# Neighbourhood attention with routed experts: spread opened with the upper half, last four chunks gated singly, VectorE adding the last three sequences

## What was changed

The upper halves of groups 0 and 1 of the spread are issued as soon as `p_hi` is there, ahead of the wait for `p_lo`. Chunks 12 and 13 are gated singly, like 14 and 15, and their rows are sent one iteration earlier. VectorE makes the additions of the second sequence of chunk 14 and of both sequences of chunk 15, after its products; GpSimd leaves them out.

```diff
--- before.py
+++ after.py
@@ -62,10 +62,14 @@
 GROUP = {r: g for g, r in ROWS.items()}
 
 
-GATED = [(c, c + 1) for c in range(0, NC - 2, 2)] + [(NC - 2,), (NC - 1,)]
+ALONE = NC - 4
+GATED = [(c, c + 1) for c in range(0, ALONE, 2)] + [(c,) for c in range(ALONE, NC)]
 GATE_OF = {c: i for i, cs in enumerate(GATED) for c in cs}
 ENDS_WITH = {cs[-1]: i for i, cs in enumerate(GATED)}
 GTILES = 2 * TPC
+
+
+POOL_ADDS = {c: (0, 1) for c in range(NC)} | {NC - 2: (0,), NC - 1: ()}
 
 
 def view(t, parts, offset, *dims, part0=0):
@@ -278,6 +282,7 @@
         s_px = sem("s_px")
         s_pv = sem("s_pv")
         s_add = sem("s_add")
+        s_add_dve = sem("s_add_dve")
         s_proj = sem("s_proj")
         s_res = sem("s_res")
         s_g = sem("s_g")
@@ -392,6 +397,20 @@
             for c in GATED[i]:
                 eng.wait_ge(s_scat[c % 4], ROUTES * (c // 4 + 1))
 
+        def add_step(eng, c, b, i, semaphore, done):
+
+            if i == 2:
+                eng.wait_ge(semaphore, done + 2)
+            to, other, n = STEPS[i]
+            into, more = (view(pv, C, CT * j + L * b, [CT, n], [1, L]) for j in (to, other))
+            return eng.tensor_tensor(into, into, more, ALU.add)
+
+        def added_by_pool(c, b):
+            return ADDS * sum((d, e) <= (c, b) for d in range(NC) for e in POOL_ADDS[d])
+
+        def added_by_dve(c, b):
+            return ADDS * sum((d, e) <= (c, b) for d in range(NC) for e in range(CB) if e not in POOL_ADDS[d])
+
         def tiles_of(i):
             return TPC * len(GATED[i])
 
@@ -413,7 +432,8 @@
         SLS = 6
         ROUTES = 16 * TOP * TPC
         ACT_HI = (1, 2)
-        ADDS = 3 * CB
+        STEPS = ((0, 4, 4), (8, 10, 2), (0, 2, 2))
+        ADDS = len(STEPS)
         SUMS = (0, 1, 8, 9, 12)
         SMS = 5
         LN_FIRST = 4 * TPC
@@ -638,13 +658,10 @@
 
             def add_up(c):
 
-                for b in range(CB):
+                for b in POOL_ADDS[c]:
                     pool.wait_ge(s_pv, NG * c + SPB * (b + 1))
-                    for i, (to, other, n) in enumerate(((0, 4, 4), (8, 10, 2), (0, 2, 2))):
-                        if i == 2:
-                            pool.wait_ge(s_add, ADDS * c + 3 * b + 2)
-                        into, more = (view(pv, C, CT * j + L * b, [CT, n], [1, L]) for j in (to, other))
-                        G.tensor_tensor(into, into, more, ALU.add).then_inc(s_add, 1)
+                    for i in range(ADDS):
+                        add_step(pool, c, b, i, s_add, added_by_pool(c, b) - ADDS).then_inc(s_add, 1)
 
             def last_products(c, par):
 
@@ -662,9 +679,9 @@
                     add_up(c)
                 if inside(2):
                     last_products(c + 2, par)
-                if inside(-3) and c - 3 < NC - 2:
+                if inside(-3) and c - 3 < ALONE:
                     send(c - 3)
-                if inside(-2) and c - 2 >= NC - 2:
+                if inside(-2) and c - 2 >= ALONE:
                     send(c - 2)
 
             over_chunks(attention)
@@ -788,25 +805,38 @@
                 ins.then_inc(s_score, 1)
 
             def spread(c, between):
-                pe.wait_ge(s_hi, c + 1)
-                pe.wait_ge(s_sc, SMS * c + SMS)
-                for g in range(NG):
+
+                def half(g, part, first):
+                    for j0, nj, b in ((0, JA, 4), (JA, JB, 5)):
+                        dst = bank[b + 2 * (g % 2)][:, 0:nj * JS].rearrange("p (j n) -> p j n", j=nj)[:, :, 0:SUB]
+                        ins = nc.tensor.matmul(dst, head_expand[:, ROWS[g], :], part[:, j0:j0 + nj, :],
+                                               start=first, stop=not first)
+                    return ins
+
+                def upper_half(g):
                     wait(pe, s_pv, NG * c + g - 1)
                     if g == 1:
                         wait(pe, s_res, c)
-                    for j0, nj, b in ((0, JA, 4), (JA, JB, 5)):
-                        dst = bank[b + 2 * (g % 2)][:, 0:nj * JS].rearrange("p (j n) -> p j n", j=nj)[:, :, 0:SUB]
-                        lhsT = head_expand[:, ROWS[g], :]
-                        nc.tensor.matmul(dst, lhsT, p_hi[:, j0:j0 + nj, :], start=True, stop=False)
-                        ins = nc.tensor.matmul(dst, lhsT, p_lo[:, j0:j0 + nj, :], start=False, stop=True)
-                    ins.then_inc(s_px, 1)
+                    half(g, p_hi, True)
+
+                pe.wait_ge(s_hi, c + 1)
+                for g in range(2):
+                    upper_half(g)
+                pe.wait_ge(s_sc, SMS * c + SMS)
+                for g in range(NG):
+                    if g > 1:
+                        upper_half(g)
+                    half(g, p_lo, False).then_inc(s_px, 1)
                     between(g)
 
             def project(c):
 
                 pe.wait_ge(s_pv, NG * c + NG)
                 for b in range(CB):
-                    pe.wait_ge(s_add, ADDS * c + 3 * b + 3)
+                    if b in POOL_ADDS[c]:
+                        pe.wait_ge(s_add, added_by_pool(c, b))
+                    else:
+                        pe.wait_ge(s_add_dve, added_by_dve(c, b))
                     for t in range(2 * b, 2 * b + 2):
                         dst = bank[6][0:TT, C * t:C * t + C]
                         for j in SUMS:
@@ -1366,6 +1396,13 @@
                                     view(v[par], C, LP * b + SUB * t, [1, KS], [1, SUB]), ALU.mult).then_inc(s_pv, 1)
                     between(g)
 
+            def add_up(c):
+                for b in range(CB):
+                    if b not in POOL_ADDS[c]:
+                        dve.wait_ge(s_pv, NG * c + SPB * (b + 1))
+                        for i in range(ADDS):
+                            add_step(dve, c, b, i, s_add_dve, added_by_dve(c, b) - ADDS).then_inc(s_add_dve, 1)
+
             def residual_stats(c):
                 dve.wait_ge(s_res, c + 1)
                 for t in range(TPC):
@@ -1491,6 +1528,7 @@
 
                 if inside(0):
                     weigh(c, par, slots_between)
+                    add_up(c)
                 elif c - 2 in ENDS_WITH:
                     for i in range(6):
                         slot_step(ENDS_WITH[c - 2], i)
```

## What the kernel has to compute

```python
x: (32, 256, 64)                       # 32 sequences
h = _L0_tok_ref(x, ...)                # 5 taps, relu, batch norm -> (32, 252, 128)
h = h + _L0_attn_ref(_layernorm(h), ...)
h = h + _L0_ffn_ref(_layernorm(h), ...)

# _L0_attn_ref: 16 heads of 8, each token looks at 13 neighbours
qkv = (x @ qkv_w + qkv_b).reshape(B, L, 3, H, hd).transpose(2, 0, 3, 1, 4)
attn = jnp.einsum('bhld,bhlkd->bhlk', q, k_win) + rpb[:, rpb_idx][None]
attn = jax.nn.softmax(attn, axis=-1)
out = jnp.einsum('bhlk,bhlkd->bhld', attn, v_win)
return out.transpose(0, 2, 1, 3).reshape(B, L, C) @ proj_w + proj_b

# _L0_ffn_ref: 8 experts of 512, the 2 most probable of each token
probs = jax.nn.softmax(xf @ Wg + bg, axis=-1)
_, top_idx = jax.lax.top_k(probs, 2)
out = sum over experts e of comb[:, e:e + 1] * (gelu(xf @ W1[e] + b1[e]) @ W2[e] + b2[e])
```

## Baseline

| | before |
|---|---|
| time, median of 3 (range) | 831.29 us (829.17 to 833.82) |
| the profiled execution: its own time | 831.94 us |
| its span | 830.2 us |
| granted TensorE clock, mean | 0.881 |
| busy: PE / DVE / ACT / POOL | 633.5 / 635.9 / 414.7 / 539.1 us |
| L800 and L801, the spread's upper and lower matmuls, 256 each | 96.9 and 93.8 us |
| L647, GpSimd's additions, 96 | 153.4 us, mean 1618 ns |
| L635, the rows' indirect DMAs, 96 | 95.3 us, mean 992 ns |
| L1365, the products with the values, 128 | 125.9 us, mean 1007 ns |
| first and last of GpSimd's additions in the trace | 120.72 and 501.11 us |
| median landing of the padding rows' stores | 4.7 us (SyncE), 5.1 us (ScalarE) |

### Profiler output for the unedited kernel

How to read it: one execution, slowest core, us unless ns; L and a number is a source line. 1 busy time by engine, 2 the same in 40 slices (tenths; PEclk the granted TensorE clock), 3 DMA queues, 4 the chain that set the end, 5 groups by cost and what they waited for, 6 DMA issues and landing times.

```text
span 830.2 us, 17245 instructions
## 1 busy us (share of the span) xinstructions
PE 633.5 (76%) x5057; PEld 417.5 (50%) x5058; DVE 635.9 (77%) x1284; ACT 414.7 (50%) x924; POOL 539.1 (65%) x520
## 2 busy tenths in 40 slices
PE   7965568889888889888889873049999999999000
PEld 3543125546535555445555443027877878787000
DVE  4657578898988988988899784238888888888265
ACT  3467435434555344555432333037777777777243
POOL 6468514556967878886887877716777777777200
PEclk9987579999989999998999997569999999999655
DMA  6444100000000000000000151522333333331597
GB/s 188 130 137 152 52 0 1 1 1 3 25 26 27 24 14 17 26 27 26 20 17 17 48 217 39 129 72 80 94 89 87 86 90 93 81 91 36 130 263 205
DMA packets 79301, 59.43 MB, mean 72 GB/s; under 512 B 8638, under 2 KB 73767, under 8 KB 78736
## 3 DMA queue, kind: packets, MB, share of 16 engines
q1 hardware_dynamic: 66800, 41.15, 17.7%
q0 software_dynamic: 10848, 16.81, 6.9%
q10 hardware_dynamic: 1600, 0.81, 0.4%
HBM read 31.80 MB, written 28.30 MB: 72 GB/s over the span
## 4 chain that ended last, share of the span: by engine, by line
PE 45%; DVE 22%; issue 11%; POOL 7%; ACT 7%; SPq 5%; DMA 3%; DVEq 0%; POOLq 0%; ACTq 0%
DVE qk L1326 8%; PE banks L800 5%; DVE chan L1365 5%; PE banks L801 5%; POOL slots L635 4%; PE banks L784 3%; PE banks L917 3%; PE banks L933 3%; PE banks L931 3%; PE banks L918 3%; PE banks L919 3%; PE banks L935 3%; PE banks L755 2%; POOL results L677 2%; SPq L528 2%
## 5 line engine op out<-in xcount | busy, mean ns | idle before, releaser
L647 POOL TENSOR_TENSOR chan<-chan 128x504 f32<-128x504 f32 (+1 forms) x96 | 153.4, 1618 | 83.2 <-DVE chan L1365 80.6
L677 POOL DMA_INDIRECT results<-pool_mem,ids x147 | 154.6, 1052 | 77.2 <-issue 47.0
L1365 DVE TENSOR_TENSOR chan<-banks,v 128x819 f32<-128x819 f32 x128 | 125.9, 1007 | 34.5 <-PE banks L801 32.0
L800 PE MATMUL banks<-p_hi,head_expand 128*128 128x504 f16 (+1 forms) x256 | 96.9, 379 | 55.1 <-issue 47.4
L635 POOL DMA_INDIRECT slots<-xrow,idx x96 | 95.3, 992 | 29.3 <-issue 25.6
L1186 ACT ACTIVATE chan<-banks,cols 128x384 f32<-128x384 f32 x196 | 103.8, 581 | 18.7 <-PE banks L919 7.9
L1589 DVE SCALAR_TENSOR_TENSOR chan<-chan 128x384 f16<-128x384 f32 x196 | 105.2, 557 | 4.5 <-ACT chan L1193 1.0
L1326 DVE TENSOR_TENSOR qk<-banks,k 128x2772 f32<-128x2772 f32 x32 | 97.0, 3035 | 8.1 <-ACT q_copy L1089 8.1
L931 PE MATMUL banks<-qk,chan 128*128 x588 | 102.5, 219 | 0.9 <-DVE chan L1589 0.8
L933 PE MATMUL banks<-qk,chan 128*128 x588 | 102.2, 219 | 0.0
L935 PE MATMUL banks<-qk,chan 128*128 x588 | 102.0, 219 | 0.0
(11 more groups left out here) (217 smaller groups left out, 1418.9 us busy)
## 6 DMA issues: line engine op xcount, KB each, us to landing
pool_mem<-slots SPq DMA_DIRECT2D x49, 198.0 KB
qk<-results SPq DMA_DIRECT2D x32, 252.0 KB
pool_mem<-in_L_ffn_W_dram SPq DMA_DIRECT2D x16, 256.0 KB, 3.0
w_halves<-pool_mem SPq DMA_DIRECT2D x32, 128.0 KB, 2.1
out_dram<-tokens SPq DMA_DIRECT2D x16, 252.0 KB
qk<-in_x_dram SPq DMA_DIRECT2D x15, 256.0 KB, 3.2
qk<-w_halves SPq DMA_DIRECT2D x1, 3072.0 KB, 11.7
results<-pool_mem,ids POOLq DMA_INDIRECT x147
```

The source lines that it names most:

```text
L647: G.tensor_tensor(into, into, more, ALU.add).then_inc(s_add, 1)
L677: pool.indirect_dma_start(out=results, out_offset=bass.IndirectOffsetOnAxis(ap=ids[(u - 2) % 4][:, k:k + 1], axis=0), in_=ys[u % 2][:, k, ...
L800: nc.tensor.matmul(dst, lhsT, p_hi[:, j0:j0 + nj, :], start=True, stop=False)
L1365: V.tensor_tensor(view(pv, C, SUB * g, [CT, KS], [1, SUB]), by_key(4 + 2 * (g % 2)), view(v[par], C, LP * b + SUB * t, [1, KS], [1, SUB]), ...
```

## A guess before measuring

Two stretches were taken to set the time: the attention's chunk loop and the tail in which GpSimd sends the last rows. Gains of 13 and 9 us, less 3 us, make 19 us: 812 us, range 802 to 822 us.

## On the chip

Faster: a run takes 2.7% less time than it did.

The kernel with the change takes 809.55 us (median; 808.08 to 810.44), beside 832.09 us before. The ratio is 0.9731 with a 95% interval of 0.9697 to 0.9764: faster by 2.7%. The span of the profiled execution went from 830.2 to 808.7 us.

The account below looks back on a forecast made before the run.

Parts of the forecast that it names:

- The loop's term: Chunk loop: early upper halves leave each chunk's path, counted as 0.8 us for each of 16 chunks, 13 us gained.
- the 2.90 us it halved: Chunk loop: TensorE's spread, from p_lo to the next projection; about half, at most 1.4 us, leaves the path.
- the cap that the forecast named: Chunk loop: GpSimd idles only 1.95 us before its additions, less in some chunks, which limits the gain.
- The tail's term: Tail: chunk 12 sent during chunk 14, only 13 to 15 remain; sending ends 12 us earlier, 9 us gained.
- The step that the padding rows end last: Tail: padding rows' stores fill the DMA engines until about 536.4 us and end last, so 9 us rather than 12.
- The costs, 3 us: Chunk 12's separate gating, some 3 us, and VectorE's additions, 2 us a sequence, mostly fall into waits; 3 us taken off.
- The feared other side: GpSimd's pace takes all the loop's gain, gating and additions lie fully on the path: 833 us; no chance of its own.
- The 11 us it put on the path: In the other side's case: gating and additions, about 11 us, fully on the path against the tail's 9 us.

## Afterwards

### Why the prediction was right, and where its terms were off

The forecast was 812 us (802 to 822) as the sum of three terms: 13 us less in the chunk loop, 9 us less in the tail, 3 us more for the added work. The time is 809.55 us. The direction, the places and the sum held; the terms did not all hold. That the sum came out 2.5 us from the time is in part luck: the tail fell 3.7 us short, the loop gave more and the costs were less than forecast, and 2.5 us more came from the expert blocks, which the change does not touch.

**The main cause** is that the spread, the matmuls that copy the probabilities to channels, opens with the upper halves of its first two groups while TensorE still waits for `p_lo`, the lower halves. With that part alone the kernel took 815.6 us instead of 833.4 us, and the loop, from the first addition to the last chunk's products, 359.9 us instead of 375.5 us. That is most of the whole change's gain.

**The loop's term, 13 us, came to 15.6 us, and its mechanism was half of the story.** The forecast was that four of the first eight matmuls leave the path behind `p_lo`, 1.0 to 1.4 us per chunk, capped by GpSimd to 0.8 us. A kernel that issues them early, throws the result away and makes them again took 823.2 us instead of 833.2 us, its loop 367.3 us. So about half of the gain (8.2 of 15.6 us) comes with nothing removed from the path; a kernel with the same order of matmuls, but none early, took 832.3 us beside 832.9 us. What the early matmuls do besides is keep the clock: before, TensorE waited 2.5 us idle ahead of the spread in chunks without gating, and behind 3 of 5 such waits the granted clock dropped to 0.50 (1.2 GHz) for the first groups; with four matmuls in the wait it stayed at 1.00 behind all 5. The Trainium skill, "TensorE: Matmul & The Clock Gate", section "What's actually happening", has it that "the default state is throttled, and activity releases the throttle"; the rows agree in these chunks: 0.50 behind most idle waits, 1.00 where the wait was filled. By that rule alone, more activity ahead of `p_lo` would speed the spread up, work removed or not. The forecast named the clock only as a reason why its 1.4 us might be 1.0 us; it took the 2.90 us it halved as work, and part of them was the half clock. From the first matmul behind `p_lo` to the start of the queries' projection the timeline of the kernel before has 2.69 us where the clock fell (311.67 to 314.36) and 1.52 us where it did not (360.94 to 362.46); after the change it is 0.83 us (303.14 to 303.97). Of 1.86 us, 1.17 us are the clock and 0.69 us the four matmuls.

The chunks sort by the clock. The time from one chunk's first addition to the next, chunks 4 to 12, with the mean granted clock of that period:

| period | before | upper halves twice | after |
|---|---|---|---|
| with gating, clock 1.00 | 24.46 | 24.43, 24.45 | none |
| with gating, 0.93 | 26.14 | 26.03 | 24.89 to 24.91 |
| with gating, 0.87 | 26.96, 27.05 | 27.26 | none |
| without, 1.00 | 23.13 | 23.09 (four) | 22.87 to 22.89 |
| without, 0.93 | 24.74 to 24.80 (three) | none | none |

At the same clock, the kernel that makes the halves twice runs like the one before; it only has more of the fast periods. In periods with gating that may be chance, since the clock stayed up in one such period of the kernel before as well. Without gating all four are fast, and the three that were not in the kernel before account for 5.1 of the 8.2 us. The work taken off the path shows where the clock is the same: 26.14 to 24.9 us, 1.2 us, in a chunk with gating, inside the forecast's 1.0 to 1.4 us. Without gating it is 0.2 us, since there GpSimd starts its additions with no idle time at all. Before, it idled 1.95 us where the clock had fallen (its additions at 318.75 us), but only 0.26 us where it had not:

```profile
366.34 9.73 POOL L647 TENSOR_TENSOR chan<-chan 128x1008 f32<-128x1008 f32 x6 [0.26 <-DVE chan L1365]
```

So the cap that the forecast named is real in every second chunk, and there the clock had used up most of it. What the removed work would bring if the clock still fell was not measured, and the two parts need not add up.

The split between clock and removed work rests on one trace of each kernel. Three kernels without early matmuls had loops of 375.5, 378.4 and 378.8 us, so each part of the loop's gain is known to some 3 us. The times agree with it: 10.0 us of 17.8 us.

**The tail's term, 9 us, came to 5.3 us, and was put down to the wrong part.** The forecast reasoned that chunk 12, gated and sent earlier, leaves three sends of 10.7 us behind the last chunk, and that the padding rows (filler in the experts' regions, whose places need the last chunk's gating) then end last. VectorE's additions stood in it only as a cost. With spread and single gating, but GpSimd making all additions, the tail (last products to first block load) took 49.1 us as against 49.5 us before: the single gating by itself gives nearly nothing, because GpSimd sends chunk 12 ahead of its additions of chunk 15, the last gating waits for these, and the padding rows' stores end last behind it. With spread and VectorE's additions, but 12 and 13 gated together, it took 45.5 us and the kernel 810.7 us, hardly more than the whole change. What counted was taking the additions off GpSimd, 4.0 us; the gating added 1.3 us to that, in one trace of each.

Three things held the term down, all in the trace after. The slots of chunk 15 come 27.4 us behind the last products (482.43 to 509.80 us) instead of 24.2 us (496.24 to 520.40), since VectorE starts the additions of its first sequence only behind all products, where GpSimd had started in their middle, and TensorE, idle until they are done, then projects at half clock (ten matmuls in 2.47 us instead of 1.33 us). GpSimd, with a chunk less to send, waits 6.18 us for the slots of chunk 14. And the last rows, issued at 521.21 us in the middle of the padding rows' burst, take 6.12 us to land instead of 2.48 us; in the five traces where the last rows were issued behind the burst they took 2.47 or 2.48 us. The step that the padding rows end last failed there: the last rows do, and they land late beside them.

**The costs, 3 us, were not seen in the loop.** With all parts it took 361.0 us, 1.1 us more than with the spread alone, which is within the scatter; what the additions cost in the tail is inside the tail's 5.3 us. VectorE's additions take 2.47 us a sequence; the forecast's estimate was 2 us, a slip, since a sequence has 1008 + 504 + 504 elements and its own rate of 819 elements in 1.0 us makes 2.46 us of them. The Trainium skill, "GPSIMD Engine Reference", section "Elementwise — side-by-side cycle accounting", measured GpSimd at 1.96 times VectorE's time for a float32 addition of 2048 elements. The trace after agrees: on average 2.34 us on GpSimd and 1.20 us on VectorE for 128x1008, a ratio of 1.95.

**The feared other side**, GpSimd's pace taking the loop's gain and the additions lying fully on the path, did not come: with the spread alone the loop kept its 15.6 us and the tail was as long as before. The 11 us it put on the path do not follow from the forecast's own terms, 3 us and three sequences of 2 us, which make 9 us.

The 2.5 us that the expert blocks took less is not explained. In the traces of the eight kernels (before, after and six variants), none of which changes them, that stretch took 282.0 to 284.5 us, with no order by part, so it is left as scatter.

### What to carry to other kernels

Where TensorE waits for one of two operands, issue what needs only the other during the wait: the matmuls leave the path, and the activity can keep the clock up for what follows (here it did in the chunks without gating from 204 to 416 us, and not in all of those with it). To tell the two apart, issue the early matmuls and throw them away. Before shortening the queue of work on an engine at the end of a pipeline, look which piece in it the others wait for: moving the last chunk's 9.7 us of additions off GpSimd paid, sending a chunk earlier ahead of them did not.

### What the runs showed of the hardware

After an idle wait of TensorE of 2.5 us the granted clock fell to half (0.50 in the windows from 312 to 315 us, 0.81 in the next); with four matmuls in the wait, 0.88 us of work that was thrown away, it did not. But a wait of that length is no sure sign: the kernel before had another of 2.50 us (to 360.94 us) and one of 3.87 us (to 337.72 us) with the clock at 1.00 behind both. What decides between them is not shown here.

While VectorE added, small pieces of GpSimd's work got longer. The timeline after has two pairs of copies ahead of a send, the first beside VectorE's additions of chunk 14 (459.26 to 461.76 us), the second not:

```profile
459.18 1.33 POOL L646 COPY pool_mem<-result_row 126x4 int32<-126x4 int32 x2
...
470.96 0.31 POOL L646 COPY xrow<-result_row 126x4 int32<-126x4 int32 x2
```

The two other traces in which VectorE makes these additions have such a pair as well, of 1.32 and 1.76 us; no other pair in the loop's second half or the tail took more than 0.61 us. The Trainium skill, "Advanced Engine Details and Errata", section "GPSIMD Details", says that GpSimd shares a read and a write interface with VectorE and conflicts with VectorE instructions that have two inputs in SBUF, as these additions have. The lines fit that, but no run isolated it, and what it cost the path was not measured.
